# A block-diagonal query operand: by DMA through a zeroed DRAM scratch, or by masks on GpSimd

## The edit

`q_over_queries` is no longer masked. The scratch in DRAM takes the whole operand, 2 MB for each of the two buffers, and is filled with zeros once from a zeroed tile by a DMA that ScalarE issues. Per batch, four DMAs write the query's values to the diagonal, and sixteen DMAs (two groups by eight values of d) read the operand to its place. The queries of a batch are stored with the place in the block outermost (16 x 16), so that a run of the diagonal is 16 values long; the weights of one block are then every 16th column of both operands. The weights' rows go by d and then by query, and the table of relative positions is laid out to match. The mask tile of `q_over_heads` grows to its full width, and SyncE's loop is written out. The store of a batch waits for the last scores of the batch two before it, which had the same buffer.

```diff
@@ -76,17 +76,14 @@
     "kl", "NW", "U0", "heads0", "U1", "S10", "v", "S11", "U2", "S12", "x2l", "S13", "U3", "gate", "S14",
     "route", "U4", "U5", "S15", "S16", "S17", "N0",
 ]
-GPSIMD_ORDER = [
-    "ln1a", "own0", "ln1b", "own1", "own2", "own3", "own4", "own5", "own6", "own7", "heads1", "NW", "ln2b",
-    "mask0", "mask1", "mask2", "mask3", "mask4", "mask5", "mask6", "mask7",
-]
+GPSIMD_ORDER = ["ln1a", "ln1b", "heads1", "NW", "ln2b"]
 
...
@@ -123,9 +120,9 @@
         q_s = sb("q_s", [128, 2, G, S], F16)
 
         k_h, k_l = sb("k_h", [128, 2, G, S], F16), sb("k_l", [64, 2, G, S], F16)
-        q_over_heads = sb("q_over_heads", [128, 2, G, NB, 128], F16)
-        q_spread_s = sb("q_spread_s", [128, 4 * HG, S], F16)
-        q_over_queries = sb("q_over_queries", [128, 2, G, 2, NB, 128], F16)
+        q_over_heads = sb("q_over_heads", [128, 2, G, 128 * NB], F16)
+        q_over_queries = sb("q_over_queries", [128, 2, G, 2, 128 * NB], F16)
+        zeros_s = sb("zeros_s", [128, 128 * NB], F16)
         v_f, v_s = sb("v_f", [128, S]), sb("v_s", [128, 2, TT, H, 2 * DH + 1], F16)
         negmax = sb("negmax", [128, G, J, 2])
         p_s = sb("p_s", [128, G, 2 * J, S])
...
@@ -148,7 +145,7 @@
         gelu_s, act2 = (work[:, n * PT_:(n + 2) * PT_].rearrange("p (r t) -> p r t", r=2) for n in (0, 2))
         out_s, yT = work[:, 4 * PT_:5 * PT_], gelu_s[:, 1, :]
         act_parts = work[:, 5 * PT_:8 * PT_].bitcast(F16).rearrange("p (r c t) -> p r c t", r=LAG, c=2)
-        q_dram = nc.dram_tensor("q_scratch", (2, DH, 4 * HG, S), F16, kind="Internal").ap()
+        q_dram = nc.dram_tensor("q_scratch", (2, 2 * G, HG, DH, QB, QB, NB), F16, kind="Internal").ap()
 
         sc = [ctx.enter_context(nc.psum_tensor(f"sc{i}", [128, 512], F32)) for i in range(4)]
         tp = [ctx.enter_context(nc.psum_tensor(f"tp{i}", [128, 512], F32)) for i in range(2)]
...
@@ -209,9 +207,9 @@
         def head_block(eng, p, g):
 
             eng.tensor_tensor(
-                q_over_heads[:, p, g, :, :].rearrange("p k (h i) -> p k h i", h=HG),
-                q_s[:, p, g, :].rearrange("p (k i) -> p k i", i=QB).unsqueeze(2).broadcast_to((128, NB, HG, QB)),
-                hm_s[:, :].rearrange("p (h i) -> p h i", h=HG).unsqueeze(1).broadcast_to((128, NB, HG, QB)),
+                q_over_heads[:, p, g, :].rearrange("p (h s) -> p h s", h=HG),
+                q_s[:, p, g, :].unsqueeze(1).broadcast_to((128, HG, S)),
+                hm_s[:, :].rearrange("p (h s) -> p h s", h=HG),
                 ALU.mult).then_inc(heads_ready[g], 1)
 
         def pt_parts(g, u):
...
@@ -235,17 +233,25 @@
             def spread_q(b, p, k):
 
                 sp.wait_ge(q_ready, b + 1)
-                for masked in queries_ready:
-                    sp.wait_ge(masked, b + 1)
+                if b < 2:
+                    sp.wait_ge(q_zeroed[p], 16)
+                else:
+                    for g in range(G):
+                        sp.wait_ge(q_spread[p][g], 16 * DH * k)
+                    sp.wait_ge(scores_done, G * J * (b - 1))
                 for g in range(G):
-                    sp.dma_start(q_dram[p][:, 2 * HG * g:2 * HG * (g + 1), :].transpose([1, 0, 2]), q_s[:, p, g, :])\
-                        .then_inc(q_stored[p], 16)
-                sp.wait_ge(q_stored[p], 16 * G * (k + 1))
+                    for part in range(2):
+                        diagonal = bass.AP(tensor=q_dram.tensor, offset=(2 * G * p + 2 * g + part) * HG * DH * QB * S,
+                                           ap=[[QB * S, HG * DH], [S + NB, QB], [1, NB]])
+                        sp.dma_start(diagonal, q_s[64 * part:64 * part + 64, p, g, :]).then_inc(q_stored[p], 16)
+                sp.wait_ge(q_stored[p], 16 * 2 * G * (k + 1))
                 for g in range(G):
-                    rows = slice(2 * HG * g, 2 * HG * (g + 1))
-                    sp.dma_start(q_spread_s[:, rows, :].rearrange("p n s -> p (n s)"),
-                                 q_dram[p][:, rows, :].rearrange("d n s -> d (n s)").unsqueeze(0)
-                                 .broadcast_to((QB, DH, 2 * HG * S))).then_inc(q_spread[p][g], 16)
+                    for d in range(DH):
+                        rows = bass.AP(tensor=q_dram.tensor,
+                                       offset=2 * (G * p + g) * HG * DH * QB * S + d * QB * S,
+                                       ap=[[S, QB], [DH * QB * S, 2 * HG], [1, S]])
+                        sp.dma_start(q_over_queries[QB * d:QB * (d + 1), p, g, :, :]
+                                     .rearrange("p c (h s) -> p (c h) s", h=HG), rows).then_inc(q_spread[p][g], 16)
 
             sp.sem_inc(out_free, 1)
             load_x(0, 1, x0_loaded)
...
@@ -267,9 +273,8 @@
             for dst, src in ((w1_stage, w1T), (w2_s, w2T), (oh_s, onehot)):
                 sp.dma_start(dst[:, :, :], src).then_inc(moe_loaded, 16)
             spread_q(1, 1, 0)
-            with sp.Fori(0, PAIRS - 1) as i:
-
-                even, odd, pair = sp.snap((2 * i + 2) * S), sp.snap((2 * i + 3) * S), sp.snap(2 * i)
+            for i in range(PAIRS - 1):
+                even, odd, pair = (2 * i + 2) * S, (2 * i + 3) * S, 2 * i
                 sp.wait_ge(v_ready, 2 * i + 1)
                 load_ctx(even, 0)
                 spread_q(2 * i + 2, 0, i + 1)
...
@@ -307,20 +311,6 @@
                 pool.wait_ge(ready_in, b + 1)
                 nc.gpsimd.tensor_tensor(xc, xc, r[:, :].unsqueeze(2).broadcast_to((128, TT, 128)), ALU.mult)\
                     .then_inc(ready_out, 1)
-
-            def mask(p, k, n):
-
-
-                g, part, h0 = n // 8, n // 4 % 2, n % 4 * 2
-                if n % 8 == 0:
-                    pool.wait_ge(q_spread[p][g], 16 * (k + 1))
-                at = HG * (2 * g + part) + h0
-                ins = nc.gpsimd.tensor_tensor(
-                    q_over_queries[:, p, g, part, :, h0 * QB:(h0 + 2) * QB].rearrange("p k (h i) -> p k h i", h=2),
-                    q_spread_s[:, at:at + 2, :].rearrange("p h (k i) -> p k h i", i=QB),
-                    qm_s[:, :].unsqueeze(1).unsqueeze(1).broadcast_to((128, NB, 2, QB)), ALU.mult)
-                if n % 8 == 7:
-                    ins.then_inc(queries_ready[g], 1)
 
             def attention(b, p, k, front, tail):
                 for step in GPSIMD_ORDER:
...
@@ -335,10 +325,6 @@
                     if front and step == "heads1":
                         pool.wait_ge(q_ready, b + 2)
                         head_block(nc.gpsimd, 1 - p, 1)
-                    if front and step[:4] == "mask":
-                        mask(1 - p, k + p, int(step[4:]))
-                    if step[:3] == "own":
-                        mask(p, k, 8 + int(step[3:]))
 
             def experts(i):
                 for e in range(EX):
...
@@ -364,6 +350,14 @@
 
         @block.scalar
         def _(act):
+            def zero_scratch(p):
+                act.dma_start(q_dram[p].rearrange("c h d j i n -> (c h d j i n)")
+                              .rearrange("(x z f) -> x z f", x=128, f=128 * NB),
+                              zeros_s[:, :].unsqueeze(1).broadcast_to((128, 2 * G, 128 * NB)))\
+                    .then_inc(q_zeroed[p], 16)
+
+            act.wait_ge(zeros_ready, 1)
+            zero_scratch(0)
             act.dma_start(g_s[:, 0:1], g_xattn.partition_broadcast(128)).then_inc(gains_loaded, 16)
             act.dma_start(g_s[:, 1:2], g_ffn.partition_broadcast(128)).then_inc(gains_loaded, 16)
             act.wait_ge(gains_loaded, 32)
...
@@ -375,7 +369,8 @@
             def front_work(step, b, p):
                 if step == "tr1":
                     act.wait_ge(tr1_done, b + 1)
-                    nc.scalar.copy(xnT[:, :], misc[:, 0:S]).then_inc(xnT_ready, 1)
+                    nc.scalar.copy(xnT[:, :].rearrange("p (i n) -> p n i", n=NB),
+                                   misc[:, 0:S].rearrange("p (n i) -> p n i", i=QB)).then_inc(xnT_ready, 1)
                 if step in ("q", "k"):
                     done, dst, bias, high = ((q_done, q_s, bq_s, q_high) if step == "q" else
                                              (k_done, k_h, bk_s, k_high))
...
@@ -455,6 +450,7 @@
             front_work("q", 0, 0)
             act.wait_ge(attn_loaded, 16 * N_ATTN)
             front_work("k", 0, 0)
+            zero_scratch(1)
             act.wait_ge(probs_cleared, 1)
             attention(0, 0, True, False)
             with act.Fori(0, PAIRS - 1) as i:
...
@@ -477,7 +473,7 @@
 
             dve.sem_inc(act_ready, 1)
             dve.sem_inc(out_ready, 1)
-            dve.sem_inc(queries_ready[0], 1)
+            nc.vector.memset(zeros_s[:, :], 0.0).then_inc(zeros_ready, 1)
 
             def stats_of(b, st, m, v, ready):
                 for t in range(TT):
...
@@ -673,13 +669,6 @@
             for step in ("kl", "v", "heads0", "heads1"):
                 front_work(step, 0, 0)
 
-            dve.wait_ge(q_spread[0][0], 16)
-            for part in range(2):
```

(55 more changed lines are left out.)

## The computation

```python
# x: (8, 256, 128), ctx: (8, 256, 128); H = 16 heads of dh = 8
def attention(query, ctx):
    q = (query @ Wq.T + bq).reshape(B, S, H, dh).transpose(0, 2, 1, 3)
    k, v = ...                                  # the same of ctx, with Wk, bk and Wv, bv
    QEr = einsum('bhsd,ld->bhsl', q, Er)        # relative positions, Er: (256, 8)
    Srel = skew(QEr)                            # pad one column in front, reshape, drop the first row
    QK = einsum('bhsd,bhtd->bhst', q, k)
    attn = where(causal, (QK + Srel) / sqrt(dh), -inf)
    return einsum('bhst,bhtd->bhsd', softmax(attn), v).transpose(0, 2, 1, 3).reshape(B, S, D)

def ffn(x):                                     # 15 experts of 128 hidden units, top 3 by softmax,
    ...                                         # and a shared one of 256: gelu(g) * h * mult, then down

x = x + tanh(g_xattn) * attention(layernorm(x), ctx_1024)
x = x + tanh(g_ffn) * ffn(layernorm(x))
```

## Baseline

| | |
|---|---|
| time, median of 3 runs (lowest to highest) | 610.99 us (610.9 to 612.23) |
| the profiled execution: its own time, its span | 613.45 us, 611.0 us |
| PE busy | 525.2 us (86%), 3592 matmuls |
| PE weight loads, beside the matmuls | 309.3 us (51%) |
| VectorE busy | 328.2 us (54%) |
| ScalarE busy | 259.7 us (43%) |
| GpSimd busy | 285.8 us (47%) |
| mean granted TensorE clock | 0.793 of full speed |
| DMA | 25.97 MB in 12885 packets, mean 43 GB/s |
| store of the query to the scratch, one group | 64 KB, 2.0 us from issue to landing |

### Profiler output for the unedited kernel

One profiled execution on the slowest core, in us unless ns is written; L12 is line 12 of the kernel. 1 busy time (PEld: TensorE's weight loads), 2 busy tenths in 40 slices (PEclk: granted clock), 3 DMA queues, 4 the chain that ended last, 5 costly groups with the idle time before them and its releaser, 6 DMA issues.

```text
span 611.0 us, 10380 instructions
## 1 busy us (share of the span) xinstructions
PE 525.2 (86%) x3592; PEld 309.3 (51%) x3592; DVE 328.2 (54%) x771; ACT 259.7 (43%) x608; POOL 285.8 (47%) x249
## 2 busy tenths in 40 slices
PE   3489778998889978999889979899879999974996
PEld 1347456576533446665643336657743347561332
DVE  3426955647756425652756523655666636544662
ACT  2025644245355424343455533434454445342453
POOL 5076273655634544733725427557544572101443
PEclk9999657667989967655779996667789998656898
DMA  3956002403300011500600000510510000000000
GB/s 81 220 213 156 0 1 67 91 2 76 73 1 1 2 30 41 116 1 0 148 1 1 1 20 11 127 31 1 126 23 1 1 1 18 1 1 1 1 0 17
DMA packets 12885, 25.97 MB, mean 43 GB/s; under 512 B 2496, under 2 KB 10480, under 8 KB 10528
## 3 DMA queue, kind: packets, MB, share of 16 engines
q1 hardware_dynamic: 12544, 25.25, 16.8%
q10 hardware_dynamic: 288, 0.00, 0.0%
HBM read 23.15 MB, written 2.10 MB: 41 GB/s over the span
## 4 chain that ended last, share of the span: by engine, by line
PE 79%; DVE 8%; ACT 5%; issue 4%; DMA 2%; DVEq 1%; POOL 1%; POOLq 0%; SPq 0%; ACTq 0%
PE tp L784 12%; PE sc L773 8%; PE sc L768 7%; PE sc L708 5%; PE sc L709 5%; PE sc L710 5%; PE sc L774 5%; PE sc L769 4%; PE sc L770 4%; PE sc L772 4%; PE acc L708 3%; PE acc L797 3%; PE tp L865 3%; PE acc L710 2%; PE acc L709 2%
## 5 line engine op out<-in xcount | busy, mean ns | idle before, releaser
L318 POOL TENSOR_TENSOR q_over_queries<-q_spread_s,qm_s 128x512 f16<-128x512 f16 x120 | 136.1, 1166 | 10.9 <-DMA q_spread_s<-q_scratch 10.9
L346 POOL TENSOR_TENSOR work<-work 128x512 f16<-128x512 f32 x68 | 78.5, 1157 | 115.3 <-ACT work L440 115.3
L587 DVE TENSOR_TENSOR pt_s<-tp,pt_s 128x512 f16<-128x512 f32 x96 | 65.3, 689 | 92.6 <-ACT pt_s L404 92.0
L404 ACT CAST pt_s<-tp 128x512 f16<-128x512 f32 x96 | 55.0, 586 | 129.9 <-PE tp L784 129.6
L418 ACT ACTIVATE p_s<-sc,negmax 128x32 f32<-128x32 f32 (+7 forms) x256 | 80.9, 383 | 46.5 <-DVE negmax L594 46.4
L784 PE MATMUL tp<-id_s,p_s 128*128 128x128 f32 x384 | 82.1, 380 | 11.8 <-issue 6.9
L641 DVE SCALAR_TENSOR_TENSOR work<-sc,b1x_s,work 128x512 f32<-128x512 f32 x68 | 51.0, 750 | 57.7 <-ACT work L445 46.1
L768 PE MATMUL sc<-erw_h,q_over_queries 128*128 128x32 f16 (+7 forms) x256 | 70.3, 274 | 10.7 <-DVE q_over_queries L678 7.2
L298 POOL TENSOR_TENSOR rstd<-var,half_s 128x2 f32<-128x2 f32 x16 | 11.1, 696 | 145.3 <-DVE var L489 145.3
L445 ACT ACTIVATE work<-sc,b1g_s 128x512 f32<-128x512 f32 x68 | 46.6, 687 | 68.8 <-PE sc L710 68.8
L784 PEld LDWEIGHTS tp<-id_s,p_s 128*128 128x128 f32 x384 | 64.2, 196 | 14.8 <-issue 13.1
(11 more groups left out here) (111 smaller groups left out, 737.4 us busy)
## 6 DMA issues: line engine op xcount, KB each, us to landing
q_spread_s<-q_scratch SPq DMA_DIRECT2D x16, 1024.0 KB, 9.6
work<-in_w1T SPq DMA_DIRECT2D x1, 2176.0 KB, 8.5
w_s<-in_w2T SPq DMA_DIRECT2D x1, 1088.0 KB, 10.9
c_s<-in_ctxT SPq DMA_DIRECT2D x8, 128.0 KB, 6.7
q_scratch<-q_s SPq DMA_DIRECT2D x16, 64.0 KB, 2.0
out<-work SPq DMA_DIRECT2D x4, 256.0 KB, 2.3
x_s<-in_x SPq DMA_DIRECT2D x1, 896.0 KB, 13.7
oh_s<-in_onehot SPq DMA_DIRECT2D x1, 180.0 KB, 12.3
```

Source lines behind the costliest of these rows:

```text
L318: ins = nc.gpsimd.tensor_tensor(q_over_queries[:, p, g, part, :, h0 * QB:(h0 + 2) * QB].rearrange("p k (h i) -> p k h i", h=2), q_spread_s ...
```

## On the chip

Change in run time: +8.2%.

The kernel after takes 670.7 us as the median of 10 runs (658.5 to 679.5), against 611.1 us before (609.2 to 626.6) in the same comparison. The ratio is 1.0824, with a 95% interval of 1.0755 to 1.0892. The profiled execution took 664.4 us, with a span of 662.4 us.

What follows compares the result with a forecast made beforehand. TensorE was taken to bound the kernel, with 79% of the chain that ended last. 611 + 20 (start) + 15 (steady part) + 20 (weight loads) - 5 (GpSimd) = 661 us; forecast 660 us, range 624 to 735 us.

Steps and rivals of the forecast that it cites:

- strided weight load: TensorE's weights for five of six score matmuls, read with a 32 B step: 1,280 loads at 15 ns each, about 20 us.
- The start: Before the first score, 2 MB of zeros must land, then about 30 us follow, less two VectorE masks: plus 20 us.
- the new way: From the query's store to its operand: store 12 to 15 us, first group's read 12 us, with completions about 30 us.
- The wait in the steady part: Way of 30 us against 26.3 us available before the next batch's first score: 4 us in four later batches, plus 15 us.
- GpSimd's 136 us: 120 masks taken off GpSimd, almost all off the path: 5 us back from earlier layer-norm work and less company for VectorE.

## Review

### Why the prediction was right, and where it was wrong

**The direction and the size were right: 660 us were forecast, within 624 to 735 us, and 670.7 us were measured. But the forecast held 15 us for a wait that did not come, and gave the main cause 20 us or more too little. The two nearly cancelled, so it is in part luck that the total came within 11 us.**

**The main cause of the slower kernel is the strided weight load, and it was undersized.** The change made TensorE load the weights of five of six score matmuls with a step of 32 B. With only that step put into the old kernel, it took 654.5 us beside 613.9 us; with only the step taken out of the new kernel, it took 619.8 us and not 670.7 us. (In both tests rows of the operand are mixed, and instructions and sizes stay.) The load of 128 columns has a floor of 140 ns with the step and 95 ns without. Short matmuls can't hide the difference: with 32 columns they start 62 ns apart and not 26 to 27 ns, at 1.2 GHz as at 2.4 GHz. The prediction had the mechanism. It read 30 to 50 ns between short matmuls from two rows, and took 15 ns for each of 1,280 loads, 20 us in all. At an equal clock it is 26 us, 20 ns a load. The prediction left out that the granted clock would not stay. With the step put into the old kernel, TensorE had 259 us at the higher of its two clock levels, 2.4 GHz, in the profiled execution, and 300 us without; with the step taken out of the new kernel it had 324 us, and 273 us with it. Why the clock goes down with the step is not shown. The two tests put the step with its clock at 40.5 and 51 us.

The Trainium skill, in SBUF — State Buffer, Door 1: The DMA port swizzle, says that SBUF is read in lines of 16 B, that at least two hits in a line are needed for full speed, and that a step of up to 8 values of two bytes is free. The 32 B step, with one hit in a line, is beyond that, and is slow here. A step of 8 B has two hits in a line and would be free by it. Put into the old kernel it was not: its load has a floor of 110 ns and not 95 ns, and the kernel is 2.0% slower. There the measurement decides.

**The start was right as a sum, and wrong in its parts.** Plus 20 us were forecast. The profiled pair shows 19.7 us: 13.9 us at the first score, and 5.8 us by the 61st score matmul, most of it because the load of the other batches' input, now queued behind sixteen reads, comes late. The forecast had blamed the length of the new way, put at 30 us. With the zeros left out and the operand read from a prepared input, that way took 15.6 us (store issued at 12.87, first score at 28.43), against 12.4 us in the old kernel. It is the zeros that cost 10.5 us. The first 2 MB, issued at 2.15 us, keep the loads of the two gains waiting until 12.3 us, and ScalarE waits for these before it copies for the first query. The second 2 MB, issued at 19.55 us, go out beside the first store and stretch it from 4.9 to 10.4 us.

**The wait in the steady part, 15 us, did not come.** This is the step that failed. The forecast had the way from the query's store to the operand at 30 us, a little more than the 26.3 us that the old kernel left for it. It put the store of 4,096 pieces of 32 B at 12 to 15 us, because the pieces are 16 times as many. In seven later batches of the new kernel, the reads followed 4.8 to 6.2 us after the store's issue, and the first group's eight reads took about 11 us, near the 12 us assumed. So the way is 15 to 17 us long, where the four batches that follow closely leave 25 to 29 us. TensorE waited for this operand once in the whole run, 16.4 us in the first batch. Time did not grow with the number of pieces as the estimate had it: from the store's issue to the reads' it was 2.7 us in the old kernel, and sixteen times the pieces made it 4.9 us. The Trainium skill, in DMA: Bandwidth & Descriptors, Specifications, puts full rate at transfers of 512 B and more. The trace agrees that small pieces are dear by the byte: 128 KB take 4.9 us in pieces of 32 B and 2.7 us in pieces of 512 B. But that is not the path here.

**No worth of GpSimd's 136 us was found, where 5 us were allowed.** TensorE's waits for GpSimd's layer norm are 12.3 us before and 11.4 us after, and VectorE's largest group takes 689 ns in both. With the masks put back on GpSimd as dead work, the kernel took 673.2 us beside 670.7 us, inside the new kernel's range of 658.5 to 679.5 us, with the same waits for GpSimd to a tenth. A gain of a few microseconds is not excluded by that.

**The sum as measured:** the two profiled executions have spans of 611.0 and 662.4 us. Their mean clocks are given as 0.793 and 0.791, but that is no equal clock. The clock record starts 57.9 us into the one and 112.8 us into the other, and the time ahead of it counts as full speed, though matmuls of 192 columns start 160 ns apart there, as at 1.2 GHz, and not 83 ns, as at 2.4 GHz. With that time taken at the lower level the means are 0.746 and 0.706. Of the 51.4 us between them, 19.7 us are the start. The strided loads at an equal clock are 26 us, of which 1 us already lies within the start. An estimate of some 7 us is left, and goes with the 27 us less at 2.4 GHz. The medians lie 59.7 us apart, 9 us more than the two profiled executions; the new kernel's profiled execution has a higher clock (0.791) than the median of its runs (0.770). With the step and the zeros both taken out of the new kernel, 8 us are left over the old one (615.8 beside 607.9 us). Its start is 9.3 us behind, 3.7 us at the first score and the rest from the late load of the input, which is enough to explain them. How whole times split into terms stays uncertain by some 10 us, as the clock moves with each edit: with only the step taken out, the kernel was 21.7 us behind after the start and 5.5 us at the end.

### What to carry to other kernels

When a layout is changed to make a DMA or a mask cheaper, look at how the matmul then reads its weights. A step of 32 B put a floor of 62 ns under every matmul that loaded its weights so, and here it outweighed 136 us taken off an engine for which TensorE waited only 12 us. Before moving work off an engine, sum up the waits for that engine on the one that sets the end. A fill that is needed only once still competes with the first loads, where nothing hides it. And before two clocks are compared, see where their record starts.

### What the runs showed of the hardware that was not expected

- The floor of the strided weight load does not follow TensorE's clock. With the step, 32-column and 64-column matmuls start 62 to 63 ns apart at 1.2 GHz and at 2.4 GHz, and 128-column ones 107 and 62 ns. With neighbouring columns 32-column matmuls start 27 and 26 ns apart, 64-column ones 53 and 32 ns, and 128-column ones 107 and 57 ns.
- The granted clock came down with the strided load, each time with the same matmuls in the kernel: 0.754 (median) against 0.794 in the old kernel, 0.770 against 0.822 in the new one. In the profiled executions, with the time ahead of the clock record taken at the lower level, it is 0.698 against 0.746 and 0.706 against 0.763. Why is not shown.
- The clock record starts 53.7 to 112.8 us into the span, by the run, and the wide score matmuls ahead of it run at the lower level in all eight traces.
- The time of one kernel spreads with the clock: the old one took from 601.4 us at 0.818 to 629.0 us at 0.761, on one chip in one session.
- 4,096 pieces of 32 B from SBUF to DRAM landed within 4.8 to 6.2 us of their issue in the later batches, and 2.7 us of that went by in issuing the four DMAs.
